# Attention scores from float32 operands in four row groups of TensorE, read by ScalarE three banks at a time

## The chip, the cores and the metric

One core of one Trainium2 chip runs the whole program. The metric is the device time of one execution in microseconds (us); the time before is the median of three runs. The profile is of one execution, taken by the hardware profiler. Engines are named as in its rows: PE is TensorE's matmul, PEld its weight load, DVE is VectorE, ACT is ScalarE, POOL is GpSimd, SP is SyncE, which here only issues DMAs.

## What is computed

A block of three residual steps over x of shape 1 x 2048 x 128, all in float32: half a mixture of experts, attention, half a mixture of experts (the same weights both times). The change touches the attention alone:

```python
x = x + 0.5 * ffn(layernorm(x))            # 9 experts, top 2
# attention, 16 heads of 8 columns
query = heads(ct_q @ Wu_q + b) + heads(rope(ct_q @ Wq_r + b))
key   = heads(ct_kv @ Wu_k + b) + heads(rope(x @ Wk_r + b))
value = heads(ct_kv @ Wu_v + b)
attn  = softmax(einsum('bhqd,bhkd->bhqk', query, key) / scale)
out   = einsum('bhqk,bhkd->bhqd', attn, value)
x = x + out @ Wo + bo
x = x + 0.5 * ffn(layernorm(x))
```

There are 2048 queries and 2048 keys in each head, and a head has 8 rows: the products that make the scores are 8 deep.

## The kernel before, in words

The program is written by hand: each engine has its own list of instructions, and semaphores order them. The stages are the first mixture of experts (up to about 150 us), the attention's preparation (to about 200 us), the heads (to about 707 us), the output projection, and the second mixture of experts.

**Preparation** (`prepare_tensor`, `prepare_vector`, `prepare_scalar`, `prepare_gpsimd`, `attention_sync`). The 2048 tokens go in four chunks of 512, each in two units: b = 0 makes keys, b = 1 makes queries, for all heads at once, so there are eight units. For each unit TensorE makes three products (L802), VectorE joins them with the cosines and sines (L892, L893, L895), and GpSimd adds the two halves into temp[FULL] (L940); for the last unit VectorE does that (L901). Then the float32 result is split into three bf16 parts: ScalarE rounds the first part (L866), GpSimd takes the rest (L944, VectorE L909 for the last unit), ScalarE rounds the second (L874), and VectorE subtracts to get the third (`third`, L881), which stands in VectorE's list between two units' work. ScalarE also squares the unit (L869) for norms (L829) that bound the scores; the largest bound (L914 to L920) gives a flag `safe`. SP writes the parts to DRAM (L1046, L1055) and reads them back in the layout that the heads want (`load_k` L954, `load_q` L959). GpSimd adds the output bias to X in one instruction of 2048 columns (L1343) after its last unit. TensorE runs ten matmuls on zeros (`keep_warm`, L412) while the flag is worked out, and the first scores stand behind them in its list.

**The score operands.** A head's 8 rows in three parts give all nine products of parts as 72 rows (`ROWS`), and with shift rows the contraction uses rows 0 to 95 (`KR` = 96) of `kslot` and `qslot`, both bf16. Three slots hold three heads. The shift rows are used only where the flag is not set; the block under `unbounded` (`maxima_sync`, `maxima_tensor`, `maxima_vector`) isn't run here.

**The heads** (`attention_tensor`, `attention_scalar`, `attention_vector`). For each of the 16 key tiles of a head, TensorE makes four score units (128 keys x 512 queries, one PSUM bank each, L1095) in two groups of two banks; three groups of two banks go round (`GB` = 3). ScalarE takes one group at a time: one Exp of 128 x 1024 from PSUM to `shared` (L1152). TensorE multiplies the exponentials with the values (L1111): vslot has 32 columns for a head, and the four matmuls of a key tile go into four 32-column groups of the array and four 32-partition parts of bank 6, accumulating over the 16 key tiles. The order on TensorE is written out in `step`: second score group of one tile, values of an earlier tile, first score group of a later one. What a matmul waits for is the exponentials that free its banks:

```python
if not (fixed and G < GB):
    pe.wait_ge(exped, G - GB + 1)
for k in range(2):
    last = nc.tensor.matmul(PS[:, 2 * (g % GB) + k, :], kslot[0:KR, r, kt * P:(kt + 1) * P],
                            qslot[0:KR, r, (2 * half + k) * CH:(2 * half + k + 1) * CH], start=True, stop=True)
```

At a head's end VectorE transposes bank 6 (`finish`, L1176), divides by the sum (`divide`) and copies the next head's values (`head_values`). SP loads a later head into the slot that is free: keys, queries and shift rows, three DMAs a head.

Of the kernel before, what the change touches and what calls it, by code (L numbers as in the profile page):

```python
# [27 lines left out]
F32 = mybir.dt.float32  # L28
# [110 lines left out]
def macaron_block(nc, ins, const, rope_cos, rope_sin, attn_w, attn_b, attn_rows, out):  # L139
    with ExitStack() as ctx:  # L140
# [65 lines left out]
        shared = sb("shared", [P, SLOTS * T], F32)  # L206
        Y = shared[:, 0:K2 * T].rearrange("p (k i d) -> p k i d", k=K2, d=D)
        OB = shared[:, K2 * T:].bitcast(F16).rearrange("p (q n) -> p q n", q=P)
        temp = shared[:, 0:8 * CH].rearrange("p (a b n) -> p a b n", a=4, b=2)
        EXP = shared[:, :].rearrange("p (b n) -> p b n", n=T)  # L210
# [10 lines left out]
        parts = wcur[:, :, :, :].rearrange("p b g n -> p (b g n)").bitcast(BF16).rearrange("p (b a n) -> p b a n", b=2, a=PARTS)  # L221
# [15 lines left out]
        sparts = sb("sparts", [P, PARTS, 2, P], BF16)  # L237
        zeros48 = sb("zeros48", [PARTS * H, P], BF16)
# [8 lines left out]
        k_dram = dram("k_dram", [P, PARTS, T], BF16)  # L247
        q_dram = dram("q_dram", [H, PARTS, HD, T], BF16)
        shift_dram = dram("shift_dram", [PARTS, H, T], BF16)
# [14 lines left out]
        consts_cast = sem("consts_cast")  # L264
# [60 lines left out]
        part0 = sem("part0")  # L325
        rest1 = sem("rest1")
        last_unit = sem("last_unit")
        part1 = sem("part1")
        part2 = sem("part2")
# [442 lines left out]
        T1, T2, FULL, REST = range(4)  # L772
# [85 lines left out]
        def prepare_scalar(act):  # L858
            for u in range(UNITS):
                if u < UNITS - 1:  # L860
                    act.wait_ge(full_q, u + 1)
                else:
                    act.wait_ge(last_unit, 1)
                if u >= 2:
                    act.wait_ge(parts_out[u % 2], (16, 16 * PARTS)[u % 2] * (u // 2))
                nc.scalar.copy(parts[:, u % 2, 0, :], temp[:, FULL, u % 2, :]).then_inc(part0, 1)  # L866
                if u >= 2:
                    act.wait_ge(norms, u - 1)
                nc.scalar.activation(square_b[:, u % 2, :], temp[:, FULL, u % 2, :], ACT.Square).then_inc(square, 1)  # L869
                if u < UNITS - 1:  # L870
                    act.wait_ge(rest1, u + 1)
                else:
                    act.wait_ge(last_unit, 2)
                nc.scalar.copy(parts[:, u % 2, 1, :], temp[:, REST, u % 2, :]).then_inc(part1, 1)  # L874

        def prepare_vector(dve):
            dve.wait_ge(rope_in, 32)

            def third(u):
                dve.wait_ge(part1, u + 1)  # L880
                nc.vector.tensor_tensor(parts[:, u % 2, 2, :], temp[:, REST, u % 2, :], parts[:, u % 2, 1, :], ALU.subtract).then_inc(part2, 1)  # L881

            for u in range(UNITS):
# [13 lines left out]
                if u == UNITS - 1:  # L897

                    dve.wait_ge(mixed, UNITS)
                    dve.wait_ge(square, u - 1)  # L900
                    nc.vector.tensor_tensor(temp[:, FULL, b, :], temp[:, T1, b, :], temp[:, T2, b, :], ALU.add).then_inc(last_unit, 1)  # L901
# [13 lines left out]
            third(UNITS - 1)  # L915
# [6 lines left out]
        def pads_gpsimd(pool):  # L922
# [4 lines left out]
            nc.gpsimd.memset(zeros48[:, :].bitcast(F32), 0.0).then_inc(pads, 1)  # L927
# [3 lines left out]
            pool.wait_ge(pads, 4)  # L931
            nc.gpsimd.memset(vslot[:, :, :, HD:HD + 1], 1.0).then_inc(pads, 1)

        def prepare_gpsimd(pool):
            for u in range(UNITS - 1):
                b = u % 2
                pool.wait_ge(mixed, u + 1)
                if u >= 2:
                    pool.wait_ge(square, u - 1)
                nc.gpsimd.tensor_tensor(temp[:, FULL, b, :], temp[:, T1, b, :], temp[:, T2, b, :], ALU.add).then_inc(full_q, 1)  # L940
                pool.wait_ge(part0, u + 1)
                if u >= 2:
                    pool.wait_ge(part2, u - 1)
                nc.gpsimd.tensor_tensor(temp[:, REST, b, :], temp[:, FULL, b, :], parts[:, b, 0, :], ALU.subtract).then_inc(rest1, 1)  # L944

        def load_head(sp, h, r, done):
            load_k(sp, h, r, slice(0, T), done)
            load_q(sp, h, r, slice(0, T), done)


        def load_k(sp, h, r, cols, done):
            rows = slice(HD * h, HD * h + HD) if isinstance(h, int) else bass.ds(h * HD, HD)
            k = k_dram[rows, :, cols].rearrange("d j n -> (d j) n").unsqueeze(0)
            sp.dma_start(kslot[0:ROWS, r, cols], k.to_broadcast([PARTS, HD * PARTS, cols.stop - cols.start])).then_inc(done, 16)  # L954

        def load_q(sp, h, r, cols, done):
            head = slice(h, h + 1) if isinstance(h, int) else bass.ds(h, 1)
            q = q_dram[head, :, :, cols].rearrange("h i d n -> (h i d) n").unsqueeze(1)
            sp.dma_start(qslot[0:ROWS, r, cols], q.to_broadcast([PARTS * HD, PARTS, cols.stop - cols.start])).then_inc(done, 16)  # L959

        def load_shift(sp, h, r, done):


            src = shift_dram[:, h, :] if isinstance(h, int) else shift_dram[:, bass.ds(h, 1), :].rearrange("a h n -> a (h n)")
            sp.dma_start(qslot[SHIFT_ROW:SHIFT_ROW + PARTS, r, :], src).then_inc(done, 16)

        HEAD_DMAS = 2
# [12 lines left out]
        def maxima_sync(sp):  # L980
# [4 lines left out]
            sp.wait_ge(m_step, 2 * PARTS + 1)  # L985
            sp.dma_start(shift_dram.rearrange("a (b g) (i q) -> (g i) a b q", b=2, q=P), sparts[:, :, :, :]).then_inc(m_out, 16)
# [4 lines left out]
            sp.wait_ge(m_out, 16 * (1 + SLOTS))  # L991

        def maxima_tensor(pe):
            with pe.Fori(0, H) as h:
                pe.wait_ge(m_head, (h + 1) * (16 * HEAD_DMAS))
                for i in range(NT):

                    pe.wait_ge(m_max, h * NT + i if i >= 1 else h * NT + 1)
                    for k in range(NC):
                        last = nc.tensor.matmul(PS[:, 4 * (i % 2) + k, :], qslot[0:KR, MAX_SLOT, i * P:(i + 1) * P],  # L1000
                                                kslot[0:KR, MAX_SLOT, k * CH:(k + 1) * CH], start=True, stop=True)
# [5 lines left out]
            pe.wait_ge(m_out, 16 * (1 + SLOTS))  # L1007

        def maxima_vector(dve):
# [9 lines left out]
            for a in range(PARTS):  # L1019
                dve.wait_ge(m_step, 2 * a + 1)  # L1020
                nc.vector.tensor_copy(sparts[:, a, :, :], snext[:, :, :]).then_inc(m_step, 1)
                dve.wait_ge(m_step, 2 * a + 2)
                nc.vector.tensor_tensor(snext[:, :, :], snext[:, :, :], sparts[:, a, :, :], ALU.subtract).then_inc(m_step, 1)

        def attention_sync(sp):
            early, tail = slice(0, (NC - 1) * CH), slice((NC - 1) * CH, T)
            sp.wait_ge(pads, 4)
            sp.wait_ge(consts_cast, 1)
            for r in range(SLOTS):
                sp.dma_start(kslot[SHIFT_ROW:SHIFT_ROW + PARTS, r, :].rearrange("a (i n) -> a i n", n=P),  # L1030
                             ones_b[0:PARTS, :].unsqueeze(1).to_broadcast([PARTS, NT, P])).then_inc(const_rows, 16)
            sp.dma_start(shift_dram.rearrange("a h (i n) -> (a h) i n", n=P),
                         zeros48[:, :].unsqueeze(1).to_broadcast([PARTS * H, NT, P])).then_inc(const_rows, 16)
            for u in range(UNITS):
                c_, b = u // 2, u % 2
                cols = slice(c_ * CH, (c_ + 1) * CH)
                if b == 0:
                    if c_ == NC - 1:

                        sp.wait_ge(const_rows, 16 * (SLOTS + 1))  # L1040
                        sp.wait_ge(parts_out[0], 16 * (NC - 1))
                        load_k(sp, 0, 0, early, head_in[0])
                        sp.wait_ge(parts_out[1], 16 * PARTS * (NC - 1))
                        load_q(sp, 0, 0, early, head_in[0])
                    sp.wait_ge(part2, u + 1)
                    sp.dma_start(k_dram[:, :, cols], parts[:, b, :, :]).then_inc(parts_out[b], 16)  # L1046
                else:
                    last = c_ == NC - 1
                    for a, done in enumerate((part0, part1, part2)):
                        sp.wait_ge(done, u + 1)  # L1050
                        if last:

                            sp.dma_start(qslot[PARTS * HD * a:PARTS * HD * (a + 1), 0, cols],
                                         parts[0:HD, b, a:a + 1, :].to_broadcast([HD, PARTS, CH])).then_inc(first_q, 16)
                        sp.dma_start(q_dram[:, a, :, cols], parts[:, b, a, :]).then_inc(parts_out[b], 16)  # L1055
            sp.wait_ge(parts_out[1], 16 * PARTS * NC)
            sp.wait_ge(parts_out[0], 16 * NC)
            load_k(sp, 0, 0, tail, first_k)
            load_head(sp, 1, 1, head_in[1])
            with unbounded(mybir.EngineType.SP, sp, safe_done):  # L1060
                maxima_sync(sp)
            load_head(sp, SLOTS - 1, SLOTS - 1, head_in[SLOTS - 1])
            with sp.Fori(1, H // SLOTS) as n:
                for r in range(SLOTS):
                    sp.wait_ge(score, (n * SLOTS + (r - SLOTS + 1)) * 32)
# [302 lines left out]
```

## Time and profile before

| | us |
|---|---|
| runs | 864.18, 865.69, 868.24 |
| median | 865.69 |
| span of the profiled execution, first instruction to last | 864.4 |
| TensorE matmul busy in the span | 768.9 |
| ScalarE busy in the span | 615.7 |

The profile's execution is its span of 864.4 us and what lies around it; that is taken as the 1.3 us by which the median of the runs is longer. Busy time of TensorE counts from a matmul's start to its modelled end, so neighbouring matmuls overlap in it. A float32 matmul shows as two records, a bf16 one as one. The time that a block of matmuls takes is therefore read from starts: from the start of the block to the start of the next.

### The profile page before, as it was taken

What the parts mean: (1) busy time and instruction counts of PE and PEld (TensorE: products, weight loads), DVE (VectorE), ACT (ScalarE), POOL (GpSimd) and SP (SyncE); (2) the same over time, 40 slices, a digit from 0 to 9 for tenths busy, and PEclk for the clock granted to TensorE, in tenths of its full rate; (3) what the DMA queues carried; (4) which work ended last, traced back from release to release, by engine and by line L of the source; (5) the groups of instructions that cost most, each with busy time, mean ns of one, the idle gap of its engine ahead of it and who ended that gap; (6) DMA issues with size and microseconds to landing.
All of it is one profiled execution on the core that took longest, in us unless ns stands there. A gap on an engine that the chain in (4) does not pass through costs nothing.

```text
span 864.4 us, 14355 instructions
## 1 busy us (share of the span) xinstructions
PE 768.9 (89%) x4890; PEld 331.0 (38%) x4891; DVE 215.1 (25%) x550; ACT 615.7 (71%) x817; POOL 196.4 (23%) x197
## 2 busy tenths in 40 slices
PE   4599993968999999999999999999999996789980
PEld 3488882422222222222222222222222234688870
DVE  7644444881000000000000000000000017644433
ACT  2143333347999999999999999999999973234332
POOL 4277773460000000000000000000000001477772
PEclk9699996988999999999999999999999997799995
DMA  9511113033000000100000100000000001011114
GB/s 282 205 43 48 47 49 119 31 100 99 25 5 29 29 1 29 30 1 28 28 1 27 28 8 20 28 21 7 28 0 0 1 1 50 24 45 44 49 47 149
DMA packets 24838, 38.96 MB, mean 45 GB/s; under 512 B 4870, under 2 KB 18938, under 8 KB 24291
## 3 DMA queue, kind: packets, MB, share of 16 engines
q1 hardware_dynamic: 19266, 26.62, 9.9%
q0 software_dynamic: 4672, 9.06, 3.6%
q10 hardware_dynamic: 864, 2.82, 0.9%
q8 instruction: 21, 0.34, 0.2%
q14 instruction: 15, 0.11, 0.0%
HBM read 27.69 MB, written 11.21 MB: 45 GB/s over the span
## 4 chain that ended last, share of the span: by engine, by line
PE 68%; issue 9%; POOL 8%; DVE 7%; DMA 5%; ACT 1%; SPq 1%; POOLq 0%; DVEq 0%; ACTq 0%
PE PS L1111 30%; PE PS L1095 29%; POOL xg L678 4%; PE PS L561 3%; DMA xg<-xn_dram,idx 2%; POOL y_dram L683 2%; PE PS L570 2%; DMA shared<-y_dram 1%; PE PS L412 1%; POOL shared L940 1%; DVE X L736 1%; DMA X<-in_L_attn_x 1%; DMA y_dram<-yt,idx 1%; PE PS L553 1%; PE PS L424 1%
## 5 line engine op out<-in xcount | busy, mean ns | idle before, releaser
L1152 ACT ACTIVATE shared<-PS 128x1024 f32<-128x1024 f32 x512 | 495.0, 1022 | 14.0 <-PE PS L1095 6.4
L1111 PE MATMUL PS<-shared,vslot 128*32 128x512 f32 x2048 | 272.3, 604 | 0.7
L1095 PE MATMUL PS<-qslot,kslot 96*128 96x512 bf16 x1024 | 265.6, 382 | 1.5 <-ACT shared L1152 0.9
L1095 PEld LDWEIGHTS PS<-qslot,kslot 96*128 96x128 bf16 x1024 | 79.1, 98 | 276.2 <-ACT shared L1152 210.5
L1176 DVE STREAM_TRANSPOSE Oq<-PS 128x512 f32<-128x512 f32 x16 | 11.5, 717 | 486.0 <-PE PS L1111 486.0
L398 POOL TENSOR_SCALAR XN<-X,mv,rstd 128x128 f32<-128x128 f32 x9 | 7.5, 843 | 536.3 <-DVE rstd L387 536.3
L561 PE MATMUL PS<-xgT,wcur 128*128 128x128 f32 x864 | 112.7, 280 | 5.6 <-DVE wcur L656 2.2
L561 PEld LDWEIGHTS PS<-xgT,wcur 128*128 128x128 f32 x864 | 101.9, 191 | 14.4 <-issue 11.6
L678 POOL DMA_INDIRECT xg<-xn_dram,idx x74 | 73.4, 992 | 60.9 <-DVE idx L481 38.9
L1111 PEld LDWEIGHTS PS<-shared,vslot 128*32 128x32 f32 x2048 | 40.5, 108 | 110.4 <-ACT shared L1152 106.8
L683 POOL DMA_INDIRECT y_dram<-yt,idx x72 | 75.1, 1043 | 31.7 <-issue 18.9
L615 ACT ACTIVATE sg<-PS 128x384 f32<-128x384 f32 x72 | 35.4, 491 | 46.3 <-PE PS L561 46.3
L649 DVE TENSOR_TENSOR hidT<-PS,sg 128x384 f32<-128x384 f32 x72 | 40.2, 558 | 102.2 <-PE PS L561 102.2
L609 ACT COPY xgT<-PS 128x128 f32<-128x128 f32 x74 | 19.7, 266 | 64.1 <-PE PS L553 64.1
L570 PE MATMUL PS<-Wd,hidT 128*128 (+1 forms) x432 | 61.5, 278 | 0.0
L570 PEld LDWEIGHTS PS<-Wd,hidT 128*128 128x128 f32 (+1 forms) x432 | 53.8, 190 | 0.5 <-issue 0.3
L412 PE MATMUL PS<-zeros_b 128*128 128x512 bf16 x86 | 28.6, 504 | 19.3 <-POOL X L755 10.8
L656 DVE COPY wcur<-Wgu 128x704 f32 x76 | 44.1, 581 | 1.6 <-issue 0.7
L625 ACT COPY yt<-PS 128x128 f32<-128x128 f32 x72 | 19.2, 267 | 31.1 <-PE PS L570 31.1
L553 PE MATMUL PS<-cst,xg 128*128 128x128 f32 x74 | 22.8, 308 | 9.2 <-DMA xg<-xn_dram,idx 7.7
L728 ACT ACTIVATE shared<-shared,wts 128x128 f32<-128x128 f32 x32 | 11.0, 394 | 20.0 <-DMA shared<-y_dram 19.8
L412 PEld LDWEIGHTS PS<-zeros_b 128*128 128x128 bf16 x86 | 10.3, 122 | 34.1 <-POOL X L755 11.1
(146 smaller groups left out, 324.1 us busy)
## 6 DMA issues: line engine op xcount, KB each, us to landing
kslot<-k_dram SPq DMA_DIRECT2D x15, 288.0 KB
qslot<-q_dram SPq DMA_DIRECT2D x15, 288.0 KB
shared<-y_dram SPq DMA_DIRECT2D x16, 256.0 KB, 6.0
xn_dram<-XN SPq DMA_DIRECT2D x2, 1024.0 KB, 6.0
Wgu<-in_L_ffn_Wg SPq DMA_DIRECT2D x1, 1584.0 KB, 9.9
Wgu<-in_L_ffn_Wu SPq DMA_DIRECT2D x1, 1584.0 KB, 14.2
k_dram<-wcur SPq DMA_DIRECT2D x4, 384.0 KB, 2.9
q_dram<-wcur SPq DMA_DIRECT2D x12, 128.0 KB, 2.3
```

The costliest lines, as they stand in the source:

```text
L412: nc.tensor.matmul(PS[:, bank, :], zeros_b[:, 0:P], zeros_b[:, :], start=True, stop=True)
L553: nc.tensor.transpose(PS[:, 0, 0:P], xg[:, r % RING, :], ident).then_inc(s.xgT_ps, 1)
L561: last = nc.tensor.matmul(PS[:, bank, n * P:(n + 1) * P], wcur[:, r % 2, half, n * P:(n + 1) * P], xgT[:, r % 2, :], start=True, stop=True)
L570: last = nc.tensor.matmul(PS[:, Y_BANK[r % 2], 0:D], hidT[0:w, r % 2, n, :], wd[0:w, bass.ds(off + n * D, D)], start=(n == 0), stop=(n == ...
L615: nc.scalar.activation(sg[:, r % 2, :], PS[:, GATE_BANK[r % 2], 0:HC * P], ACT.Silu).then_inc(s.silu, 1)
L649: nc.vector.tensor_tensor(hidT[:, r % 2, :, :].rearrange("p n t -> p (n t)"), PS[:, UP_BANK[r % 2], 0:HC * P], sg[:, r % 2, :], ALU.mult). ...
L656: nc.vector.tensor_copy(wcur[:, r % 2, :, 0:F], w[:, bass.ds(off, 2 * F)].rearrange("p (g n) -> p g n", g=2)).then_inc(s.wcur, 1)
L678: nc.gpsimd.indirect_dma_start(xg[:, j % RING, :], None, xn_dram[f], bass.IndirectOffsetOnAxis(idx[:, 0, j:j + 1], 0)).then_inc(s.xg[j % R ...
L683: nc.gpsimd.indirect_dma_start(y_dram[f], bass.IndirectOffsetOnAxis(idx[:, 1, j:j + 1], 0), yt[:, j % RING, :], None, bounds_check=NO_ROW ...
L1095: last = nc.tensor.matmul(PS[:, 2 * (g % GB) + k, :], kslot[0:KR, r, kt * P:(kt + 1) * P], qslot[0:KR, r, (2 * half + k) * CH:(2 * half + ...
L1111: last = nc.tensor.matmul(PS[32 * q:32 * q + 32, 6, :], vslot[:, r, kt, :], EXP[:, v % SLOTS, q * CH:(q + 1) * CH], start=(kt == 0), stop= ...
L1152: nc.scalar.activation(EXP[:, v % SLOTS, half * 2 * CH:(half + 1) * 2 * CH].rearrange("p (b n) -> p b n", b=2), PS[:, b:b + 2, :], ACT.Exp ...
```

## The change

Queries and keys are no longer split: they go to DRAM whole, as float32. A slot holds a head's 8 rows and a shift row (`KR` = 9) four times over, at partitions 0, 32, 64 and 96, and query chunk c is held in group c alone, so a score unit for chunk c is a float32 matmul of nine rows in row group c of the array. There are two slots and not three. A head's 64 score units are taken in order three at a time (22 takes, the last of one unit): two sets of three PSUM banks take turns, ScalarE's Exp takes up to 1536 columns, and the exponentials go round a ring of four takes. The values keep their form, but each slot has its own bank (6 or 7), so that the transposition of one head reads a bank that the next head doesn't write. TensorE's order is one take of scores ahead by two, then the values of every key tile whose last unit lies in the take just read.

```diff
-PARTS = 3
-ROWS = PARTS * PARTS * HD
+ROWS = HD
-KR = 96
-SLOTS = 3
+KR = ROWS + 1
+RG = NC
+GROUP = P // RG
+HALF = T // RG
+SLOTS = 2
-GB = 3
+TAKE = 3
+HEAD_UNITS = NT * NC
+HEAD_TAKES = -(-HEAD_UNITS // TAKE)
+RING_TAKES = 4
...
-        qslot = sb("qslot", [P, SLOTS, T], BF16)
-        kslot = sb("kslot", [P, SLOTS, T], BF16)
+        qslot = sb("qslot", [P, SLOTS, HALF], F32)
+        kslot = sb("kslot", [P, SLOTS, T], F32)
...
         def prepare_scalar(act):
...
-                nc.scalar.copy(parts[:, u % 2, 0, :], temp[:, FULL, u % 2, :]).then_inc(part0, 1)
...
-                nc.scalar.copy(parts[:, u % 2, 1, :], temp[:, REST, u % 2, :]).then_inc(part1, 1)
         def prepare_vector(dve):
...
-                if 1 <= u < UNITS - 1:
-                    third(u - 1)
-            dve.wait_ge(part0, UNITS)
-            nc.vector.tensor_tensor(temp[:, REST, 1, :], temp[:, FULL, 1, :], parts[:, 1, 0, :], ALU.subtract).then_inc(last_unit, 1)
-            third(UNITS - 2)
...
         def pads_gpsimd(pool):
...
-            nc.gpsimd.memset(qslot[64:P, :, :].bitcast(F32), 0.0)
-            nc.gpsimd.memset(kslot[64:P, :, :].bitcast(F32), 0.0).then_inc(pads, 1)
...
+        def shift_rows_gpsimd(pool):
+            nc.gpsimd.memset(kslot[:, :, :], 1.0).then_inc(pads, 1)
+            nc.gpsimd.memset(qslot[:, :, :], 0.0).then_inc(pads, 1)
         def prepare_gpsimd(pool):
...
-                nc.gpsimd.tensor_tensor(temp[:, REST, b, :], temp[:, FULL, b, :], parts[:, b, 0, :], ALU.subtract).then_inc(rest1, 1)
...
         def load_k(sp, h, r, cols, done):
...
-            sp.dma_start(kslot[0:ROWS, r, cols], k.to_broadcast([PARTS, HD * PARTS, cols.stop - cols.start])).then_inc(done, 16)
+            for g in range(RG):
+                sp.dma_start(kslot[g * GROUP:g * GROUP + ROWS, r, cols], k_dram[rows, cols]).then_inc(done, 16)
+        def load_q(sp, h, r, cols, groups, done):
...
+            for g in range(groups):
+                sp.dma_start(qslot[g * GROUP:g * GROUP + ROWS, r, cols],
+                             q_dram[head, g, :, cols].rearrange("h d n -> (h d) n")).then_inc(done, 16)
...
+        V_BANK = 2 * TAKE
+        def take_units(t):
+            return range(t * TAKE, min((t + 1) * TAKE, HEAD_UNITS))
...
+            def scores(n, t):
...
+                if not (fixed and n == 0 and t < 2):
+                    pe.wait_ge(exped, n * (SLOTS * HEAD_TAKES) + (t - 1))
+                for j, unit in enumerate(take_units(th)):
+                    kt, c_ = unit // NC, unit % NC
+                    rows = slice(c_ % RG * GROUP, c_ % RG * GROUP + KR)
+                    last = nc.tensor.matmul(PS[:, TAKE * (t % 2) + j, :], kslot[rows, r, kt * P:(kt + 1) * P],
+                                            qslot[rows, r, c_ // RG * CH:(c_ // RG + 1) * CH], start=True, stop=True)
                 last.then_inc(score, 1)
...
+            def last_take(v):
+                return v // NT * HEAD_TAKES + (v % NT * NC + NC - 1) // TAKE
+            def body(n, ahead_too=True):
+                fixed = isinstance(n, int)
+                v = 0
+                for t in range(SLOTS * HEAD_TAKES):
+                    if ahead_too or t + 2 < SLOTS * HEAD_TAKES:
+                        scores(n, t + 2)
+                    else:
+                        pe.wait_ge(exped, n * (SLOTS * HEAD_TAKES) + (t + 1))
+                    while v < SLOTS * NT and last_take(v) == t:
+                        values(n, v)
+                        v += 1
...
+            def exps(n, t):
...
+                nc.scalar.activation(EXP[:, u:u + m, :], PS[:, b:b + m, :], ACT.Exp, scale=SCORE_SCALE).then_inc(exped, 1)
...
-                nc.vector.transpose(Oq[:, :], PS[:, 6, :]).then_inc(o_copied, 1)
+                nc.vector.transpose(Oq[:, :], PS[:, V_BANK + r, :]).then_inc(o_copied, 1)
```

The DMAs that fill constant rows of kslot go; the two memsets of `shift_rows_gpsimd` stand in GpSimd's list between the first layernorm and the first experts. SP issues four key, four query and four shift DMAs a head. ScalarE waits, ahead of its first Exp, for the last writes of the preparation to DRAM and for the last query rows, because the exponentials' ring lies where temp lay.

## Rows read from the trace of the kernel before

**Rows 1.** The page: busy time of each engine, and the span in 40 slices.

```profile
PE 768.9 (89%) x4890; PEld 331.0 (38%) x4891; DVE 215.1 (25%) x550; ACT 615.7 (71%) x817; POOL 196.4 (23%) x197
...
PE   4599993968999999999999999999999996789980
...
ACT  2143333347999999999999999999999973234332
...
PEclk9699996988999999999999999999999997799995
```

**Rows 2.** The page: the chain that ended last, by engine and by line.

```profile
PE 68%; issue 9%; POOL 8%; DVE 7%; DMA 5%; ACT 1%; SPq 1%; POOLq 0%; DVEq 0%; ACTq 0%
PE PS L1111 30%; PE PS L1095 29%; POOL xg L678 4%; PE PS L561 3%; DMA xg<-xn_dram,idx 2%; POOL y_dram L683 2%; PE PS L570 2%; DMA shared<-y_dram 1%; PE PS L412 1%; POOL shared L940 1%; DVE X L736 1%; DMA X<-in_L_attn_x 1%; DMA y_dram<-yt,idx 1%; PE PS L553 1%; PE PS L424 1%
```

**Rows 3.** Busy time by stretch; the clock granted to TensorE stands after POOL.

```profile
core 0: us, PE busy (x) PEld busy (x) DVE busy (x) ACT busy (x) POOL busy (x), PEclk, DMA share, GB/s
...
300.00:400.00 100.00, 99.79 (x612) 23.67 (x604) 4.36 (x12) 98.10 (x103) 0.00 (x0) 1.00 0.07 20
400.00:500.00 100.00, 99.82 (x611) 23.66 (x611) 4.34 (x12) 98.13 (x102) 0.00 (x0) 1.00 0.06 18
500.00:600.00 100.00, 99.82 (x612) 23.67 (x610) 4.35 (x12) 98.11 (x103) 0.00 (x0) 1.00 0.06 18
```

**Rows 4.** Timeline from 400.0 to 404.2 us: start, length, engine, line, operation.

```profile
400.07 1.06 PE L1111 MATMUL PS<-shared,vslot 128*32 128x512 f32 x8
...
401.07 1.04 PE L1095 MATMUL PS<-qslot,kslot 96*128 96x512 bf16 x4
...
402.04 1.06 PE L1111 MATMUL PS<-shared,vslot 128*32 128x512 f32 x8
403.03 0.55 PEld L1095 LDWEIGHTS PS<-qslot,kslot 96*128 96x128 bf16 x4 [0.84 <-ACT shared L1152]
403.04 1.04 PE L1095 MATMUL PS<-qslot,kslot 96*128 96x512 bf16 x4
...
404.00 0.64 PE L1111 MATMUL PS<-shared,vslot 128*32 128x512 f32 x4
```

**Rows 5.** Timeline of ACT alone, three windows with one Exp in each.

```profile
400.67 1.02 ACT L1152 ACTIVATE shared<-PS 128x1024 f32<-128x1024 f32 x1
...
401.71 1.02 ACT L1152 ACTIVATE shared<-PS 128x1024 f32<-128x1024 f32 x1
...
402.63 1.02 ACT L1152 ACTIVATE shared<-PS 128x1024 f32<-128x1024 f32 x1
```

**Rows 6.** Waits from 200 to 710 us: total us, times, longest.

```profile
PEld PS L1095 <- ACT shared L1152: 210.5, 252, 0.8
...
ACT shared L1152 <- PE PS L1095: 6.4, 9, 5.1
...
PE PS L1095 <- ACT shared L1152: 0.9, 3, 0.3
PE PS L1095 <- DMA qslot<-wcur: 0.7, 1, 0.7
```

**Rows 7.** Timeline of PE alone, 170.9 to 178 us: full-array float32 products.

```profile
171.47 2.84 PE L802 MATMUL PS<-XNT,aw 128*128 128x512 f32 x6
174.15 1.05 PE L806 MATMUL PS<-aw,XNT 128*128 128x128 f32 x8
175.04 2.74 PE L802 MATMUL PS<-XNT,aw 128*128 128x512 f32 x6
```

**Rows 8.** Timeline at the end of the last head.

```profile
703.80 2.78 PE L1111 MATMUL PS<-shared,vslot 128*32 128x512 f32 x24
...
706.65 0.72 DVE L1176 STREAM_TRANSPOSE Oq<-PS 128x512 f32<-128x512 f32 x1 [27.90 <-PE PS L1111]
```

**Rows 9.** Groups by line: busy us, mean ns | idle before.

```profile
L1152 ACT ACTIVATE shared<-PS 128x1024 f32<-128x1024 f32 x512 | 495.0, 1022 | 14.0 <-PE PS L1095 6.4 <-issue 0.3
...
L406 ACT COPY XNT<-PS 128x512 f32<-128x512 f32 x12 | 7.0, 586 | 15.2 <-PE PS L424 15.2
```

**Rows 10.** Timeline of the end of the preparation, 181 to 206 us.

```profile
183.32 0.74 DVE L895 SCALAR_TENSOR_TENSOR shared<-PS,ab,shared 128x512 f32<-128x512 f32 x1
...
185.65 1.09 DVE L881 TENSOR_TENSOR wcur<-shared,wcur 128x512 bf16<-128x512 f32 x1 [1.59 <-ACT wcur L874]
...
186.66 0.74 DVE L892 SCALAR_TENSOR_TENSOR shared<-PS,ab,cosT 128x512 f32<-128x512 f32 x1
...
188.02 4.50 POOL L1343 TENSOR_TENSOR X<-X,bo_rows 128x2048 f32<-128x2048 f32 x1
...
188.88 4.20 DVE L901 TENSOR_TENSOR shared<-shared 128x512 f32<-128x512 f32 x1
...
193.76 0.69 DVE L909 TENSOR_TENSOR shared<-shared,wcur 128x512 f32<-128x512 f32 x1
...
195.88 4.31 PE L412 MATMUL PS<-zeros_b 128*128 128x512 bf16 x10
...
198.54 0.70 SPq L1053 DMA_DIRECT2D qslot<-wcur  x1
...
200.86 1.46 PE L1095 MATMUL PS<-qslot,kslot 96*128 96x512 bf16 x6 [0.67 <-DMA qslot<-wcur]
...
204.94 1.06 PE L1111 MATMUL PS<-shared,vslot 128*32 128x512 f32 x8
```

**Rows 11.** Timeline of SP's queue: the DMAs of one head.

```profile
231.19 0.80 SPq L954 DMA_DIRECT2D kslot<-k_dram  x1
232.20 0.82 SPq L959 DMA_DIRECT2D qslot<-q_dram  x1
233.22 0.33 SPq L965 DMA_DIRECT2D qslot<-shift_dram  x1
```

**Rows 12.** Timeline of POOL up to the first expert's gather.

```profile
5.12 2.66 POOL L930 MEMSET kslot<- 64x3072 f32 x1
...
11.97 2.51 POOL L398 TENSOR_SCALAR XN<-X,mv,rstd 128x128 f32<-128x128 f32 x3 [3.94 <-DVE rstd L387]
33.77 1.20 POOL L678 DMA_INDIRECT xg<-xn_dram,idx  x1 [19.29 <-DVE idx L481]
```

More of the change, by code:

```diff
@@ L771, in macaron_block @@
         UNITS = 2 * NC
-        T1, T2, FULL, REST = range(4)
+        T1, T2, FULL = range(3)
         def fold_tensor(pe):
@@ L961, in load_shift @@
         def load_shift(sp, h, r, done):
-            src = shift_dram[:, h, :] if isinstance(h, int) else shift_dram[:, bass.ds(h, 1), :].rearrange("a h n -> a (h n)")
-            sp.dma_start(qslot[SHIFT_ROW:SHIFT_ROW + PARTS, r, :], src).then_inc(done, 16)
-        HEAD_DMAS = 2
+            head = slice(h, h + 1) if isinstance(h, int) else bass.ds(h, 1)
+            src = shift_dram[head, :].rearrange("h (g n) -> h g n", g=RG)
+            for g in range(RG):
+                at = g * GROUP + SHIFT_ROW
+                sp.dma_start(qslot[at:at + 1, r, :], src[:, g, :]).then_inc(done, 16)
@@ L969, in unbounded @@
+        HEAD_DMAS = 2 * RG
         def unbounded(engine_type, eng, ready):
@@ L998, in maxima_tensor @@
                     pe.wait_ge(m_max, h * NT + i if i >= 1 else h * NT + 1)
+                    c_ = i // (CH // P)
+                    rows = slice(c_ % RG * GROUP, c_ % RG * GROUP + KR)
+                    at = c_ // RG * CH + i % (CH // P) * P
                     for k in range(NC):
-                        last = nc.tensor.matmul(PS[:, 4 * (i % 2) + k, :], qslot[0:KR, MAX_SLOT, i * P:(i + 1) * P],
-                                                kslot[0:KR, MAX_SLOT, k * CH:(k + 1) * CH], start=True, stop=True)
+                        last = nc.tensor.matmul(PS[:, 4 * (i % 2) + k, :], qslot[rows, MAX_SLOT, at:at + P],
+                                                kslot[rows, MAX_SLOT, k * CH:(k + 1) * CH], start=True, stop=True)
                     last.then_inc(m_score, 1)
@@ L1025, in attention_sync @@
         def attention_sync(sp):
             early, tail = slice(0, (NC - 1) * CH), slice((NC - 1) * CH, T)
[L1027 to L1033, printed above, removed]
+            sp.wait_ge(pads, 6)
@@ L1042, in attention_sync @@
                         load_k(sp, 0, 0, early, head_in[0])
[L1043 to L1046, printed above, removed]
-                else:
[L1048 to L1055, printed above, removed]
@@ new lines, in values @@
+            def values(n, v):
+                fixed = isinstance(n, int)
+                r, kt = v // NT, v % NT
+                if kt == 0:
+                    pe.wait_ge(head_v, n * SLOTS + (r + 1))
+                    if not (fixed and n == 0):
+                        pe.wait_ge(o_copied, n * SLOTS + (r - 1))
+                for c_ in range(NC):
+                    t, j = divmod(kt * NC + c_, TAKE)
+                    u = (r * HEAD_TAKES + t) % RING_TAKES * TAKE + j
+                    last = nc.tensor.matmul(PS[32 * c_:32 * c_ + 32, V_BANK + r, :], vslot[:, r, kt, :], EXP[:, u, :],
@@ L1112, in values @@
                                             start=(kt == 0), stop=(kt == NT - 1))
                 last.then_inc(pv, 1)
-            def step(u0, v, left=2):
-                if left >= 1:
-                    scores(u0, v + 1, 1)
-                if not (isinstance(u0, int) and u0 + v == 0):
-                    values(u0, v - 1)
-                if left >= 2:
-                    scores(u0, v + 2, 0)
+            def last_take(v):
+                return v // NT * HEAD_TAKES + (v % NT * NC + NC - 1) // TAKE
@@ L1124, in attention_tensor @@
             pe.wait_ge(v_done, 4)
-            pe.wait_ge(pads, 5)
-            pe.wait_ge(const_rows, 16 * (SLOTS + 1))
+            pe.wait_ge(pads, 6)
             with unbounded(mybir.EngineType.PE, pe, safe_done):
                 maxima_tensor(pe)
-            scores(0, 0, 0)
-            scores(0, 0, 1)
-            scores(0, 1, 0)
-            for v in range(BODY):
-                step(0, v)
-            with pe.Fori(1, H // SLOTS) as n:
-                for v in range(BODY):
-                    step(n, v)
@@ L1137, in attention_tensor @@
-            last = (H // SLOTS) * BODY
-            for v in range(NT):
-                step(last, v, left=NT - 1 - v)
-            values(last, NT - 1)
-        def attention_scalar(act):
-            def exps(u0, v):
-                fixed = isinstance(u0, int)
-                U = (u0 if fixed else u0 * BODY) + v
-                for half in range(2):
-                    g = 2 * v + half
-                    act.wait_ge(score, U * 2 + (half + 1))
-                    if half == 0 and not (fixed and U < SLOTS):
-                        act.wait_ge(pv, U - SLOTS + 1)
-                    b = 2 * (g % GB)
-                    nc.scalar.activation(EXP[:, v % SLOTS, half * 2 * CH:(half + 1) * 2 * CH].rearrange("p (b n) -> p b n", b=2),
-                                         PS[:, b:b + 2, :], ACT.Exp, scale=SCORE_SCALE).then_inc(exped, 1)
-            for v in range(BODY):
-                exps(0, v)
+            scores(0, 0)
@@ new lines, in attention_tensor @@
+            scores(0, 1)
+            body(0)
+            with pe.Fori(1, H // SLOTS - 1) as n:
+                body(n)
+            body(H // SLOTS - 1, ahead_too=False)
+        def attention_scalar(act):
+            def exps(n, t):
+                fixed = isinstance(n, int)
+                r, th = t // HEAD_TAKES, t % HEAD_TAKES
+                act.wait_ge(score, n * (SLOTS * HEAD_TAKES) + (t + 1))
+                if not (fixed and n == 0 and t < RING_TAKES):
+                    b = t - RING_TAKES
+                    vb = ((b % HEAD_TAKES * TAKE + TAKE - 1) // NC if b % HEAD_TAKES < HEAD_TAKES - 1 else NT - 1) + b // HEAD_TAKES * NT
+                    act.wait_ge(pv, n * (SLOTS * NT) + (vb + 1))
+                m = len(take_units(th))
+                u = t % RING_TAKES * TAKE
+                b = TAKE * (t % 2)
+                nc.scalar.activation(EXP[:, u:u + m, :], PS[:, b:b + m, :], ACT.Exp, scale=SCORE_SCALE).then_inc(exped, 1)
+            act.wait_ge(parts_out[1], 16 * NC)
+            act.wait_ge(parts_out[0], 16 * NC)
+            act.wait_ge(first_q, 16)
+            for t in range(SLOTS * HEAD_TAKES):
+                exps(0, t)
@@ L1157, in attention_scalar @@
             with act.Fori(1, H // SLOTS) as n:
-                for v in range(BODY):
-                    exps(n, v)
-            for v in range(NT):
-                exps((H // SLOTS) * BODY, v)
+                for t in range(SLOTS * HEAD_TAKES):
+                    exps(n, t)
         def attention_vector(dve):
```

147 lines of the change are left out of this document (53 added, 94 removed).

## The prediction

> **What bounds the kernel now.** I read the busy times and slices first [rows 1]: TensorE is busy for 89% of the span and ScalarE for 71%, and both are full over the same long stretch, the heads. The chain of waits [rows 2] then puts 59% of the span on two TensorE lines, the scores (L1095) and the values (L1111), and 1% on all of ScalarE. By stretch [rows 3], TensorE is 99.8% busy and ScalarE 98%, at a granted clock of 1.00 (2.4 GHz). Two engines that full have to be told apart by the timeline.
>
> One key tile takes (404.00 - 400.07) / 2 = 1.965 us [rows 4]: the values' block, 8 records for four float32 matmuls, holds 1.00 us to the start of the scores; four bf16 score matmuls hold 0.97 us. ScalarE's two Exp of that tile start 0.92 us apart once and 1.04 or 1.05 us the other time [rows 5]: back to back they take 0.92, so it could do the tile in 1.84 and loses 0.12 waiting. Waits on it are weak evidence: the list names ScalarE for 210.5 us of idle time of the score *weight loads* [rows 6], but the matmuls themselves waited for it 0.9 us in three cases. And in rows 4 and 5 the scores of 403.04 need only Exps that had ended by 401.69 and 402.73. So TensorE sets the pace, with ScalarE 6% behind it. The clock has nothing left to give there.
>
> **The change in the heads, price by price.** 256 key tiles at 1.965 are 503.0 us now.
>
> Values: unchanged, 16 blocks a head at 1.00 each, the change of operand shape to the scores included [rows 4].
>
> Scores, work: a float32 product of 512 columns in the whole array costs (2.68 - 0.10) / 3 = 0.86 us: six records hold 2.68 us from 171.47 to 174.15, of which 0.10 is the start, since six that follow no change of shape show 2.74 and not 2.84 [rows 7]. A bf16 one costs (1.46 - 1.04) / 2 = 0.21 [rows 10, 4]. So a score unit becomes four times as dear, unless row groups run side by side. No row group runs in this trace. The nearest row is the values: four float32 matmuls in four column groups, one block behind another, take (2.78 - 1.06) / 2 = 0.86 us [rows 8, 4], the price of one. I take the same for row groups: a take of up to three units costs 0.86. Ends: 0.86 below; three in a row, 2.58, above. I take the lower since it is the same data type, the same number of columns and the same kind of split of the array.
>
> By the Trainium skill ("TensorE: Matmul & The Clock Gate", Part 3: Packing small matmuls — row/col tiling), matmuls in different row groups run concurrently, and four row tiles of 512 columns were measured at 3.07 times one after another, not 4. As an estimate from that page, three units would take up to 4/3.07 of one, 1.12 us, and the sum below would come to about 1060 us; the values' rows show four full at a time, and no run here shows row groups.
>
> Here is the point that decides: a take has three units, not four, and 64 units in threes are 22 takes a head. Before, a head's scores were 16 blocks of four bf16 matmuls; now they are 22 blocks that each cost a whole float32 product, the last for a single unit.
>
> Scores, changes of shape: TensorE's list puts values behind take t for 16 of the 22 values of t, so in six places a head two takes of scores follow each other: 10 single blocks and 6 pairs. A block that follows the values pays the start of a 128-column float32 weight load, 0.10 [rows 7], and the change back to the values, 0.97 - 4 x 0.215 = 0.11 [rows 4]: 0.86 + 0.10 + 0.11 = 1.07. A pair is 1.07 + 0.86 = 1.93. Ends: 0.95 for a block if the load is hidden and the change costs 0.09; 1.28 if three groups' loads come one after another (0.11 each: 8 products' loads go in 0.89 us [rows 7]).
>
> Sum per head: 10 x 1.07 + 6 x 1.93 + 16 x 1.00 = 38.3 us; 16 heads 612.5, that is **+109.5 us**. By the ends, 36.4 a head (+79) to 41.6 (+163).
>
> ScalarE: 512 columns more cost 1022 - 586 = 436 ns [rows 9], so an Exp of 1536 takes 1.46, or 1.36 back to back (0.10 overlap, 1.02 against 0.92 [rows 5]), and one of 512 takes 0.49. A head is 21 x 1.36 + 0.49 = 29.1 us, less than TensorE's 38.3 and less than its own 32 x 0.92 = 29.4 now by little. A take of scores waits for the Exp of two takes earlier, and two blocks of TensorE's work, which lie between, last 1.9 us or more where one Exp lasts 1.46; so I expect no matmul to wait for it: the gain on ScalarE is worth nothing, and its idle time grows to a quarter.
>
> Two value banks: a head's first values no longer wait for the transposition, 0.72 [rows 8]; that wait shows nowhere in rows 6, so nothing.
>
> SP: twelve DMAs a head for three. At 0.80, 0.82 and 0.33 each [rows 11], 4 of each are 7.8 us of issuing, in a head of 38, into the slot that the previous head left: hidden unless a load needs over 30 us. The key tail of the first head is needed only at take 16.
>
> **The preparation.** Four splitting steps a unit go. What they cost at the end: the last query unit's L892 starts at 186.66 because `third` stood ahead of it on VectorE, waiting 1.59 for a rounding [rows 10]; L895 of the unit before had ended at 184.06. So it starts up to 2.6 us earlier, and GpSimd, without its L944, starts L1343 about 2.3 us earlier. L901, which took 4.20 beside it where the like L909 took 0.69, stays stretched and ends some 2.9 earlier. Behind L901 the last query rows no longer pass three rounds of splitting and six DMAs, but TensorE's ten zero matmuls still stand in line: they end at 200.19, 0.7 ahead of the first score now. Together **-3.0 us**; ends 0 and -4. ScalarE's new wait for the last writes lies ahead of its first Exp, which needs the scores anyway.
>
> Moved memsets: from ahead of the layernorm to behind it, some 5,100 columns by 2.66 / 3072 each is 4.4 us on GpSimd [rows 12], which then idles 19.3 us for the indices. Hidden for GpSimd; if they slow VectorE as L1343 slows L901, up to +4.4. I take 0.
>
> **Sum.** 864.4 + 109.5 - 3.0 = 970.9 of span, and 1.3 around it as for the median: **972 us**. Ends: 865.7 + 79 - 4 = 941, and 865.7 + 163 + 4 = 1033.
>
> **Rivals.**
>
> *ScalarE sets the pace (faster).* If a take's scores cost so little that TensorE keeps up, the heads last 16 x 29.1 = 465 us, 38 less, and with the preparation it comes to about 824. The place is the score block: the head is no longer than now if 22 blocks fit into 31.4 + 0.2 - 16.0 = 15.6 us, 0.71 each, and ScalarE decides below about 0.60. For it: it is 98% busy and only 6% behind. Against it: 0.71 is less than the 0.86 that one float32 product costs in every row that shows one, so a row group of nine rows would have to be quicker per column than the whole array. Chance 6%, and 2% for the point between, within 0.5% of now. The Trainium skill ("TensorEngine Tiling (Array Packing)", PSUM Bottleneck) says that tiling speeds up TensorE but not the reading of PSUM, which may then bind; this rival is that case.
>
> *The row groups don't run side by side.* Then the change doesn't do what it says: 64 units a head at 0.86 are 55.0 us, 16 starts and changes at 0.21 are 3.4, values 16.0: 74.4 a head, 1190 in all, total about 1550 us. For it: nothing here has run in row groups, and float32 is four times bf16. Against it: column groups run four abreast in float32. Chance 7%; 3% for something between, around 1060 to 1300.
>
> *Heads wait for their loads.* Only if the twelve DMAs and their landing pass a head's 38 us, five times their issue time; 1%, inside the range at first.
>
> **Numbers.** The forecast's case has 81%. Its range, 935 to 1040, takes in both ends of the score block and of the preparation, 941 to 1033, with some 6 us on either side for the values' price, read to 0.01 in 256 blocks (2.6 us), and the spread of the runs (4 us); the rivals lie outside it. About 4.3 us (0.5%) can be told from no change. Slower 92%, same 2%, faster 6%.
>
> **What would show it.** Right: records of the scores in float32 from 9 rows, three starting within some 0.02 us of each other and again about 0.43 later; 1.07 from the scores' start to the values, 1.00 back; 6 places a head where two takes follow each other, 0.86 apart; TensorE still near 100% busy from 200 to 810, ScalarE near 75%, with gaps that end on the scores; first scores near 198. Wrong: starts 0.86 apart inside a take (groups in turn); TensorE idle while Exps stand back to back (ScalarE binds); score blocks near 1.28 with loads in a row (upper end); the values' blocks longer than 1.00, whose price I took as unchanged; matmuls that wait for a slot's DMA.

## The result, and the profile after

The changed kernel takes 1517.7 us (median of 4 runs, 1516.2 to 1519.3) against 865.4: a ratio of 1.753, with a 95% interval of 1.747 to 1.758. The forecast was 972, in a range of 935 to 1040: the direction was right, and five sixths of the loss were missed.

The page of the changed kernel gives the cause away in its second part, read beside [rows 1]. These are its busy times and its slices:

```profile
PE 1422.0 (94%) x5914; PEld 461.6 (30%) x5915; DVE 214.0 (14%) x541; ACT 608.6 (40%) x641; POOL 185.3 (12%) x190
...
PE   3997889999999999999999999999999999997993
...
PEclk7998865555555555555555555555555555557997
```

TensorE is as full as before. But the line PEclk shows 5 tenths all through the heads, where it showed 9 (0.9 and more). By stretch:

```profile
202.00:206.00 4.00, 2.32 (x13) 0.69 (x12) 0.00 (x0) 2.39 (x2) 0.00 (x0) 0.93 0.34 67
206.00:210.00 4.00, 3.61 (x12) 1.34 (x12) 0.00 (x0) 3.13 (x3) 0.00 (x0) 0.50 0.24 29
210.00:220.00 10.00, 10.00 (x42) 1.90 (x44) 0.00 (x0) 4.36 (x3) 0.00 (x0) 0.50 0.00 0
300.00:400.00 100.00, 100.00 (x360) 21.14 (x352) 1.40 (x4) 43.66 (x31) 0.00 (x0) 0.50 0.02 4
```

The figure behind POOL's is the granted clock: 0.93 while the first scores run, 0.50 (1.2 GHz, the lower of its two levels) from 206 us to the heads' end, with TensorE busy 100% of the time. Before it was 1.00 [rows 3]. So a full engine is no sign of a fast one. TensorE's and ScalarE's timeline, to be read beside [rows 4]:

```profile
599.98 2.08 PE L1070 MATMUL PS<-qslot,kslot 9*128 9x512 f32 x6
601.99 0.20 PEld L1085 LDWEIGHTS PS<-shared,vslot 128*32 128x32 f32 x8 [1.50 <-issue]
602.00 1.94 PE L1085 MATMUL PS<-shared,vslot 128*32 128x512 f32 x8
602.20 1.45 ACT L1129 ACTIVATE shared<-PS 128x1536 f32<-128x1536 f32 x1 [2.52 <-PE PS L1070]
603.86 0.51 PEld L1070 LDWEIGHTS PS<-qslot,kslot 9*128 9x128 f32 x6 [1.67 <-ACT shared L1129]
603.86 2.08 PE L1070 MATMUL PS<-qslot,kslot 9*128 9x512 f32 x6
```

A block of scores (three matmuls, six records, from nine rows) holds 2.02 us to the values, and the values hold 1.86 to the next scores. The values' instructions are unchanged, and they took 1.00 before [rows 4]: both kinds of block are nearly twice what the prediction took. The six records of a block, read one by one, start within 0.02 us of each other in threes, so the row groups do run side by side. Where two takes follow each other, four units start within 0.02 us, the fourth in the group that the first take leaves free. ScalarE waits 2.52 us between two Exps.

The whole difference between the two profiled executions, 1514.8 - 864.4 = 650.4 us of span, stands in four stretches: the heads grew from 505.7 to 1156.5 (+650.8); the attention's first products came 6.8 later (157.8 to 164.6); from there to the first scores it took 37.7 and not 43.1 (-5.4); what follows the heads took 155.9 and not 157.8 (-1.9).

### The profile page after: what moved, and what is told of

Read it like the earlier page. It is cut to its first block, busy times and chain, and to the rows that moved or that the text cites. A ratio compares the mean times of both kernels' runs of the same rounds, so it can differ in the third digit from the quotient of the medians.

```text
span 1514.8 us, 16303 instructions
## 1 busy us (share of the span) xinstructions
PE 1422.0 (94%) x5914; PEld 461.6 (30%) x5915; DVE 214.0 (14%) x541; ACT 608.6 (40%) x641; POOL 185.3 (12%) x190
## 4 chain that ended last, share of the span: by engine, by line
PE 84%; issue 4%; DVE 4%; POOL 3%; DMA 3%; ACT 1%; SPq 0%; POOLq 0%; DVEq 0%; ACTq 0%
PE PS L1070 45%; PE PS L1085 32%; POOL xg L679 2%; PE PS L562 2%; DMA xg<-xn_dram,idx 2%; PE PS L803 1%; PE PS L571 1%; POOL y_dram L684 1%; PE PS L413 1%; DMA shared<-y_dram 1%; PE PS L512 1%; DVE XN L392 0%; PE PS L425 0%; DVE X L737 0%; DMA X<-in_L_attn_x 0%
## 5 line engine op out<-in xcount | busy, mean ns | idle before, releaser
L1129 ACT ACTIVATE shared<-PS 128x1536 f32<-128x1536 f32 x352 | 497.0, 1412 | 654.1 <-PE PS L1070 654.1
L1070 PE MATMUL PS<-qslot,kslot 9*128 9x512 f32 x2048 | 694.8, 1119 | 2.1 <-ACT shared L1129 2.1
L1085 PE MATMUL PS<-shared,vslot 128*32 128x512 f32 x2048 | 495.4, 1061 | 0.0
L1070 PEld LDWEIGHTS PS<-qslot,kslot 9*128 9x128 f32 x2048 | 195.9, 311 | 523.3 <-ACT shared L1129 398.2
L1085 PEld LDWEIGHTS PS<-shared,vslot 128*32 128x32 f32 x2048 | 51.7, 141 | 384.7 <-issue 384.0
L684 POOL DMA_INDIRECT y_dram<-yt,idx x72 | 74.9, 1040 | 31.8 <-issue 18.3
L803 PE MATMUL PS<-XNT,aw 128*128 128x512 f32 x48 | 22.0, 598 | 0.0
```

What stands on the lines that cost most here:

```text
L684: nc.gpsimd.indirect_dma_start(y_dram[f], bass.IndirectOffsetOnAxis(idx[:, 1, j:j + 1], 0), yt[:, j % RING, :], None, bounds_check=NO_ROW ...
L803: return nc.tensor.matmul(PS[:, bank, :], aw[:, AW[w], :], XNT[:, c_ * CH:(c_ + 1) * CH], start=True, stop=True)
L1070: last = nc.tensor.matmul(PS[:, TAKE * (t % 2) + j, :], kslot[rows, r, kt * P:(kt + 1) * P], qslot[rows, r, c_ // RG * CH:(c_ // RG + 1) * ...
L1085: last = nc.tensor.matmul(PS[32 * c_:32 * c_ + 32, V_BANK + r, :], vslot[:, r, kt, :], EXP[:, u, :], start=(kt == 0), stop=(kt == NT - 1))
L1129: nc.scalar.activation(EXP[:, u:u + m, :], PS[:, b:b + m, :], ACT.Exp, scale=SCORE_SCALE).then_inc(exped, 1)
```

## The experiments

Ratios are against runs of the kernel before on the same chip, whose median was 864.7 us in both sets.

### 32 rows and not 9

```diff
 GROUP = P // RG
+KR = GROUP
```

> The changed kernel with 32 rows instead of 9 in each row group's score matmul; rows 9 to 31 hold ones in the keys and zeros in the queries, so the scores are the same and no instruction is added. Theory (the clock fell to 0.50 because nine rows leave most of the array without work): granted clock near 1.00 from 200 us on, score blocks 1.07 us, values' blocks 1.00, heads about 612 us instead of 1156, time about 973. Rival 1 (32-row groups or float32 scores as such lower the clock): clock 0.50, about 1517. Rival 2 (rows of zeros count as no work): clock 0.50, about 1517.

Measured: 975.6 us, ratio 1.129 (1.127 to 1.131). By stretch, and in TensorE's timeline:

```profile
300.00:400.00 100.00, 99.79 (x668) 25.63 (x669) 4.37 (x12) 79.00 (x58) 0.00 (x0) 1.00 0.07 11
```

```profile
400.93 1.13 PE L1071 MATMUL PS<-qslot,kslot 32*128 32x512 f32 x6
401.99 1.07 PE L1086 MATMUL PS<-shared,vslot 128*32 128x512 f32 x8
402.99 1.13 PE L1071 MATMUL PS<-qslot,kslot 32*128 32x512 f32 x6
404.05 1.07 PE L1086 MATMUL PS<-shared,vslot 128*32 128x512 f32 x8
405.05 1.99 PE L1071 MATMUL PS<-qslot,kslot 32*128 32x512 f32 x12
```

The clock is back at 1.00. A score block holds 401.99 - 400.93 = 1.06 us and a block of values 1.00. The medians over all are 1.064 for 144 blocks of three, 1.916 for 94 pairs (twelve records) and 0.996 for the values: the prices that the prediction worked out for this clock, 1.07, 1.93 and 1.00. The same instructions, in the same order, for the same scores, take 542 us less only because the array's rows that held nothing now hold ones, multiplied by zeros. Both rivals fall: with the same tile shape and float32 the clock is 1.00, and the rows that brought it back multiply zeros. It dips once, in the first ten us of the heads (0.57 from 206 to 210 us).

### The other way round: few rows in the kernel before

```diff
-KR = 96
+KR = 9
```

> The kernel before with 9 of its 96 contraction rows in the bf16 score matmuls; it leaves out all products of parts but the first part of the queries with three of the eight columns. Theory (few rows lower the clock, whatever the data type): clock near 0.50 in the heads, blocks about 1.9 times as long, heads 900 to 960 us instead of 505, time 1260 to 1320. Rival (it is float32 or concurrent row groups that lower it): clock 1.00, about 865.

Measured: 1316 us, in one run. The bf16 kernel in the stretch from 300 us and in TensorE's timeline:

```profile
300.00:400.00 100.00, 100.00 (x329) 16.70 (x328) 2.80 (x8) 52.97 (x55) 0.00 (x0) 0.50 0.04 12
```

```profile
399.98 1.94 PE L1111 MATMUL PS<-shared,vslot 128*32 128x512 f32 x8
401.85 1.88 PE L1095 MATMUL PS<-qslot,kslot 9*128 9x512 bf16 x4
403.66 1.94 PE L1111 MATMUL PS<-shared,vslot 128*32 128x512 f32 x8
```

Without float32 scores, without concurrent groups, the clock is 0.50 again, the four bf16 matmuls hold 1.81 us and not 0.97, and the values 1.87. So few rows are enough for it by themselves.

### 32 rows in one group of the kernel before

```diff
-KR = 96
+KR = 32
```

> The kernel before with 32 of its 96 contraction rows in the bf16 score matmuls, all in the first row group; it leaves out two thirds of the products of parts. If it is the rows in use within the 32-row group that keep the clock up: clock 1.00, about 865 us. If it is the share of the whole array at work: clock below 1.00, time between 865 and the 1316 of the run with 9 rows.

Measured: 1300 us, in one run. The stretch from 300 us:

```profile
300.00:400.00 100.00, 100.00 (x332) 16.68 (x324) 2.80 (x8) 52.97 (x55) 0.00 (x0) 0.50 0.04 12
```

The rows in use within a 32-row group are therefore not what keeps the clock at 1.00: with 32 full rows in one group at a time it is 0.50 as with 9, while with three groups of 32 side by side, above, it is 1.00. In these runs the heads had 0.50 where the score matmuls use up to 36 rows of the whole array at once, and 1.00 where they use 96 or more. No run has a number between.

### The memsets back ahead of the layernorm

```diff
+            shift_rows_gpsimd(pool)
             layernorm_gpsimd(pool, S[0].ln)
-            shift_rows_gpsimd(pool)
```

This is the run with 32 rows and this edit.

> The run with 32 rows, with the two memsets of the slots put back ahead of the first layernorm in GpSimd's list. Theory (in the changed kernel they run beside VectorE's normalisation, which took 7.83 us instead of 3.59, and shift all that follows): the normalisation back at 3.6, the first gather near 34 instead of 40.5 us, 4 to 7 us less than the run with 32 rows. Rival (the shift comes from elsewhere in the first stage): no difference.

Measured: 970.8 us, 4.8 below the run with 32 rows (968.7 to 973.1 against 975.4 to 977.5). In the changed kernel VectorE's and GpSimd's timelines show:

```profile
12.01 7.83 DVE L392 TENSOR_SCALAR XN<-X,mv,rstd 128x128 f32<-128x128 f32 x13
...
14.54 3.51 POOL L914 MEMSET kslot<- 128x4096 f32 x1
17.99 0.95 POOL L915 MEMSET qslot<- 128x1024 f32 x1
```

Here it is, with the memsets first:

```profile
2.21 3.52 POOL L915 MEMSET kslot<- 128x4096 f32 x1
5.66 0.96 POOL L916 MEMSET qslot<- 128x1024 f32 x1
...
12.28 3.59 DVE L393 TENSOR_SCALAR XN<-X,mv,rstd 128x128 f32<-128x128 f32 x13
...
34.18 1.20 POOL L680 DMA_INDIRECT xg<-xn_dram,idx  x1 [19.33 <-DVE idx L483]
```

13 normalisations of VectorE take 3.59 us with no memset beside them and 7.83 beside the memsets: 4.24 more, for 4.46 of memset. Read one by one in the changed kernel, eleven of them last 0.33 to 0.44 us and two last 4.77 and 4.58; these two end at 19.0 and 19.1, the memsets at 18.9. The first gather starts at 34.2; it started at 40.5 in the changed kernel and at 33.8 before [rows 12].

### Takes of two, so that four units make a block

```diff
-TAKE = 3
+TAKE = 2
+SETS = 3
-RING_TAKES = 4
+RING_TAKES = 6
...
-                if not (fixed and n == 0 and t < 2):
-                    pe.wait_ge(exped, n * (SLOTS * HEAD_TAKES) + (t - 1))
+                G = n * SLOTS * HEAD_TAKES + t
+                if G >= SETS:
+                    pe.wait_ge(exped, G - SETS + 1)
...
-                        scores(n, t + 2)
+                        scores(n, t + SETS)
```

> 32 rows in each row group as in the run with 32 rows, and takes of two banks in three sets instead of three banks in two sets, so that four units in four different row groups follow each other between two blocks of values (the loops of TensorE and ScalarE over heads are written out). Theory (a block of scores costs one float32 product whatever the number of groups in it up to four): with the clock at 1.00, 1.07 + 1.00 = 2.07 us a key tile, heads 530 us, time about 891; that is some 82 below the run with takes of three. Rival (what costs is the number of units): the same time as the run with takes of three, about 973.

Measured: 916.4 us, ratio 1.060 (1.058 to 1.062): 59 us below takes of three, so the number of blocks is what costs; but 25 short of 891. TensorE's timeline:

```profile
500.57 1.06 PE L1087 MATMUL PS<-shared,vslot 128*32 128x512 f32 x8
501.57 1.14 PE L1072 MATMUL PS<-qslot,kslot 32*128 32x512 f32 x8
502.64 1.07 PE L1087 MATMUL PS<-shared,vslot 128*32 128x512 f32 x8
503.64 1.40 PE L1072 MATMUL PS<-qslot,kslot 32*128 32x512 f32 x8
504.97 0.64 PE L1087 MATMUL PS<-shared,vslot 128*32 128x512 f32 x4
```

One block holds 1.07 us, as expected for four groups at once, the next 1.33. In the second, by single starts, two of the four units come 0.27 late, just behind the end of an Exp. Over all heads 126 of 253 blocks have such a late pair, 103 by about 0.18 and 23 by about 0.27. I put that down to the order of the list and tried the order of the kernel before:

```diff
-                    while v < SLOTS * NT and last_take(v) == t:
+                    while v < SLOTS * NT and last_take(v) == t - 1:
```

> The run with takes of two, with each block of values one take later in TensorE's list, as in the kernel before. Theory (the 25 us by which that run missed its 891 are the second pair of units in a block, which waits for an Exp and then starts some 0.27 us late, in every other block): all four units start together, 2.07 us a key tile, heads 530 us, time 889 to 893. Rival (four float32 row groups are slower than three or than four column groups): score blocks stay at 1.17 us in the mean, time about 916.

Measured: 916.6 us, no change. That theory of the remedy falls, and so does its rival in spite of the time that it names, since undelayed blocks of four hold 1.07. The wait stays: by single starts in the run before this one the late pair's weight load begins 0.05 us after the Exp that it needs has ended. What fits, though no run here tested it, is that four concurrent units end together, where bf16 pairs ended 0.43 apart; ScalarE, at 90% busy, then gets both its Exps at the same moment, and the second set of banks comes free too late for every other block.

### Two fp16 parts in full row groups

The experiments say what is wanted: full groups, one pass for each matmul and few blocks. The last version keeps the row groups and the takes of three, splits queries and keys into two fp16 parts, and fills each group's 32 rows with the four products of parts, the layout of the kernel before with `PARTS` = 2. It needs no memset of the slots.

```diff
-ROWS = HD
-KR = ROWS + 1
+PARTS = 2
+ROWS = PARTS * PARTS * HD
+KR = ROWS
-        qslot = sb("qslot", [P, SLOTS, HALF], F32)
-        kslot = sb("kslot", [P, SLOTS, T], F32)
+        qslot = sb("qslot", [P, SLOTS, HALF], F16)
+        kslot = sb("kslot", [P, SLOTS, T], F16)
...
+                nc.scalar.copy(parts[:, u % 2, 0, :], temp[:, FULL, u % 2, :]).then_inc(part0, 1)
...
+                nc.gpsimd.tensor_tensor(parts[:, b, 1, :], temp[:, FULL, b, :], parts[:, b, 0, :], ALU.subtract).then_inc(part1, 1)
...
+                sp.dma_start(kslot[g * GROUP:g * GROUP + ROWS, r, cols], k.to_broadcast([PARTS, HD * PARTS, cols.stop - cols.start])).then_inc(done, 16)
...
+                sp.dma_start(qslot[g * GROUP:g * GROUP + ROWS, r, :], q.to_broadcast([PARTS * HD, PARTS, CH])).then_inc(done, 16)
```

> The changed kernel's four row groups and takes of three, with operands of two fp16 parts and their four products in the 32 rows of a group, so that a score matmul is one pass and not two half-rate ones, and no row is empty; no memset of the slots. It leaves out the shift rows for large scores, whose branch isn't run here. Theory (TensorE's time per take decides until it is below one Exp of 1536 columns): score blocks 0.42 us, pairs 0.64, values 1.00, 24 us a head on TensorE, so ScalarE sets the pace at 29.1 us a head, heads 466 us, time 825 to 832, clock 1.00. Rival (the clock falls again, as the array works less): time 1000 or more, clock 0.50 to 0.80.

Measured: 822.3 us, ratio 0.9505 (0.9483 to 0.9526): 42 us faster than the kernel before, and a little below the 825 to 832 expected. By stretch, in the waits from 200 to 670 us, and in the timeline:

```profile
300.00:400.00 100.00, 82.31 (x666) 16.18 (x670) 4.33 (x12) 99.73 (x77) 0.00 (x0) 1.00 0.06 20
```

```profile
PE PS L1065 <- ACT shared L1124: 79.3, 89, 2.7
...
ACT shared L1124 <- PE PS L1065: 1.7, 4, 1.0
```

```profile
302.13 0.39 PE L1065 MATMUL PS<-qslot,kslot 32*128 32x512 f16 x3
302.45 1.06 PE L1080 MATMUL PS<-shared,vslot 128*32 128x512 f32 x8
303.47 0.39 PE L1065 MATMUL PS<-qslot,kslot 32*128 32x512 f16 x3
303.79 1.07 PE L1080 MATMUL PS<-shared,vslot 128*32 128x512 f32 x8
```

Three fp16 units hold 0.32 us, where 0.42 was expected. ScalarE is at 99.7%, TensorE waits for it 79.3 us and it for TensorE 1.7: the pace has changed hands, and 16 heads last 467.3 us, near the 466 that were expected from the sum of the Exps. The clock stays at 1.00 with TensorE busy 82%.

## Why the prediction was wrong

**The step that failed** is in its first part: "at a granted clock of 1.00", and "the clock has nothing left to give there". I read the clock as a fixed property of the stage and asked only whether it could rise. Every duration in the sum was taken at 1.00, and none of the rivals had it fall. The changed kernel ran its heads at 0.50, and that is 541 us of the 546 by which the time passed the forecast: 1156.5 measured against 505.7 + 109.5 = 615.2 forecast, from the first score to the last values. The runs with 32 rows and with 9 and 32 rows in the kernel before show the cause: how few rows of the array the score matmuls use. The row that could have warned was there: the score line reads 96*128 before, and the diff makes it 9*128, which is 27 rows of 128 at once, or 36 at the start of a pair, for more than half of the heads' time.

By the Trainium skill ("TensorE: Matmul & The Clock Gate", Part 1: The HAM clock gate) the default state is throttled and activity releases the throttle, and its advice is to avoid gaps between matmuls. Two levels, 0.50 and 1.00, are what the traces show too. But here TensorE had no gap, 100.00 us busy in 100, and still got 0.50: to avoid gaps was not enough, and the measurement decides.

**What held.** Row groups run side by side, as taken from the values' column groups: with 32 rows, a pair of takes holds 1.916 - 1.064 = 0.85 us more than a single one, against the 0.86 taken. (Its second three do not all start 0.86 behind the first, as foreseen: the fourth unit, in the free group, starts ahead of that.) The Trainium skill ("TensorE: Matmul & The Clock Gate", Part 3: Packing small matmuls — row/col tiling) has four row tiles at 3.07 times. The traces agree that they are concurrent and show less loss: a block of four holds 1.07 us with takes of two, a block of one unit 1.05 in the run with 32 rows. The count of blocks, 22 a head in 10 single ones and 6 pairs, is that of the trace (160 single, with the 16 of one unit, and 94 pairs and a start block). At a clock of 1.00 the forecast's own working comes near the time measured, 975.6 against 972, but in part because its misses cancel. Against the sum, the profile of the run with 32 rows has the first products 5.2 us later (the memsets, below), the preparation 3.2 shorter, the heads 3.2 longer (618.4 against 615.2), and what follows them 2.5 shorter. In the heads the prediction expected no matmul to wait for an Exp. In 15 places, one near each change of head, the second take of a pair does, and the pair holds about 2.27 us and not 1.92: some 5 us in all.

**Moved memsets: 0 taken, 4.8 measured**, the end that I had named and set aside. The prediction priced GpSimd, which idles there, and took nothing for the VectorE instruction that the memsets came to lie beside. The Trainium skill ("SBUF — State Buffer", Who interferes with whom) says that VectorE and GpSimd share a pair of ports that one of them holds for a whole instruction, and names tensor_scalar among VectorE's operations that can want it; the trace agrees: 13 of them took 7.83 us and not 3.59.

**The preparation: -3.0 taken, -5.4 measured** (-6.2 in the two runs with 32 rows, 36.9 against 43.1). Right in its place: the last query unit's first step came 3.8 earlier relative to the first products, since `third` no longer stood ahead of it (2.6 taken). Of the other 1.6, about 0.7 is the wait between the zero matmuls and the first scores, which is gone, and the zero matmuls start 8.3 behind that step and not 9.2.

**ScalarE as the pace** was the rival on the faster side. It was wrong for this change, by the price that I gave against it: at 1.06 a block is above 0.71. The fp16 run shows the other side of the same line: at 0.32 a block ScalarE decides, and its 467 us of heads are near the 465 worked out for that rival.

**Row groups in turn**, 7% at about 1550, came close to the measured time and is wrong all the same: starts of three and four units within 0.02 us exclude it. A time alone doesn't name its cause; the clock line does.

## What to carry to other kernels

Ahead of a change that makes matmuls use fewer rows, ask what it does to TensorE's clock: here it halved for all matmuls of the stage, the unchanged ones too, and padding with zeros brought it back without one more instruction. Count blocks between changes of shape, not units: where groups ran side by side a block held 1.05 us with one unit, 1.06 with three and 1.07 with four. And when an instruction is moved to an idle engine's slot, look at what the neighbouring engine runs there.

## What the runs showed of the hardware that I had not expected

The granted clock in the heads, past their first 11 us and with TensorE 99.8% busy or more in all but the last: 0.50 with 27 to 36 rows of the array in use in the score matmuls (nine in each of three or four groups), with 9, and with 32 in one group; 1.00 with 96, in one matmul or in three side by side, with 128 in four, and with 96 in fp16. The run whose added rows multiply zeros had 1.00 like the others. The values' matmuls read all 128 rows and hold two fifths to a half of the heads' time, and the clock was 0.50 all the same. Why what follows the heads took 1.9 us less in the changed kernel stays open.
